# Prefix states ahead of the loop in linear attention, and an additive position bias in softmax attention

**Profile.** The page is one execution under the profiler, slowest core; times in us unless marked ns, Lnnn a source line. Parts: engine busy times, 40 slices in busy tenths (PEclk is TensorE's granted clock), DMA queues, the critical chain, the costliest instruction groups (busy, mean ns, idle before and its releaser), DMA issues.

```text
span 6040.5 us, 44500 instructions; the slowest of 8 cores (6001.4 to 6040.5 us)
## 1 busy us (share of the span) xinstructions
PE 3272.7 (54%) x12082; PEld 1166.4 (19%) x12082; DVE 1968.3 (33%) x2911; ACT 1083.1 (18%) x1034; POOL 160.1 (3%) x204
## 2 busy tenths in 40 slices
PE   6534555555547544444444445441565667675858
PEld 2112222222211201011010110100222223232323
DVE  3683444444414033433334333343010101010103
ACT  1011111111101132222322223220101011111010
POOL 0000000000000000000000000000000000000000
PEclk9665555555578855555555565555787778787867
DMA  2001000000010201010010110000221111111121
GB/s 61 4 9 9 6 6 6 6 6 6 1 14 1 27 8 17 0 17 13 5 17 0 17 17 0 14 6 8 20 19 18 16 23 28 14 28 15 28 31 61
DMA packets 178842, 91.41 MB, mean 15 GB/s; under 512 B 135188, under 2 KB 168340, under 8 KB 178580
## 3 DMA queue, kind: packets, MB, share of 16 engines
q0 software_dynamic: 158080, 70.99, 9.7%
q1 hardware_dynamic: 15586, 17.14, 0.9%
q10 hardware_dynamic: 4932, 0.43, 0.1%
HBM read 150.85 MB, written 8.67 MB: 26 GB/s over the span
## 4 chain that ended last, share of the span: by engine, by line
PE 48%; DVE 20%; ACT 11%; DMA 10%; issue 8%; DVEq 1%; POOLq 0%; ACTq 0%; POOL 0%; SPq 0%
PE psB L924 7%; ACT scratch L906 4%; PE psA L1222 4%; PE psB L1229 4%; PE psA L895 4%; DVE scratch L722 4%; DVE scratch L937 3%; DVE scratch L915 3%; DMA scratch<-rel_stack 2%; PE psA L570 2%; PE psB L1164 2%; PE psA L1256 2%; PE psA L1158 2%; PE psB L1256 2%; DMA scratch<-up_w 2%
## 5 line engine op out<-in xcount | busy, mean ns | idle before, releaser
L924 PE MATMUL psB<-scratch 128*68 128x512 bf16 x1024 | 473.4, 589 | 727.8 <-DVE scratch L915 537.6
L915 DVE TENSOR_TENSOR scratch<-scratch 128x1024 bf16<-128x1024 bf16 x512 | 353.9, 692 | 1050.2 <-ACT scratch L906 1049.9
L906 ACT ACTIVATE scratch<-psA 128x1024 bf16<-128x1024 f32 x512 | 496.8, 1020 | 916.2 <-PE psA L895 916.2
L1222 PE MATMUL psA<-xnT,scratch 128*128 128x512 bf16 x1024 | 435.3, 425 | 166.8 <-DMA scratch<-gate_w 110.4
L1229 PE MATMUL psB<-xnT,scratch 128*128 128x512 bf16 x1024 | 433.7, 424 | 40.1 <-DMA scratch<-up_w 27.0
L1158 PE MATMUL psA<-xnT,scratch 128*128 128x512 bf16 x512 | 215.1, 420 | 263.3 <-DMA scratch<-sgwT 259.4
L924 PEld LDWEIGHTS psB<-scratch 128*68 128x68 bf16 x1024 | 95.9, 141 | 1120.2 <-issue 1119.2
L724 PE MATMUL psB<-scratch,c_onb 1*64 1x256 bf16 x128 | 49.6, 387 | 477.1 <-DVE scratch L722 477.1
L1240 DVE TENSOR_TENSOR scratch<-scratch 128x2048 bf16<-128x2048 bf16 x32 | 39.2, 1226 | 812.7 <-ACT scratch L1238 812.7
L895 PE MATMUL psA<-big,scratch 64*128 64x512 bf16 x1024 | 281.5, 611 | 7.9 <-DVE scratch L951 4.4
L1164 PE MATMUL psB<-xnT,scratch 128*128 128x512 bf16 x512 | 213.5, 417 | 26.1 <-DMA scratch<-suwT 23.6
(11 more groups left out here) (241 smaller groups left out, 4163.8 us busy)
## 6 DMA issues: line engine op xcount, KB each, us to landing
scratch<-rel_stack POOLq DMA_DIRECT2D x16, 992.0 KB, 8.1
scratch<-x SPq DMA_DIRECT2D x16, 512.0 KB, 3.6
scratch<-gate_w POOLq DMA_DIRECT2D x16, 512.0 KB, 6.0
scratch<-up_w POOLq DMA_DIRECT2D x16, 512.0 KB, 7.7
scratch<-down_w POOLq DMA_DIRECT2D x16, 512.0 KB, 13.4
y<-scratch SPq DMA_DIRECT2D x16, 512.0 KB, 2.6
scratch<-WqkvT POOLq DMA_DIRECT2D x24, 256.0 KB, 4.6
scratch<-sgwT POOLq DMA_DIRECT2D x16, 256.0 KB, 4.8
```

The costliest lines, as they stand in the source:

```text
L906: P.op("scalar", lambda eng, ab=ab, sp0=sp0: eng.activation(ab.ap(), psA[:, sp0:sp0 + 1024], AF.Exp), reads=[pk(psA, [sp0 // 512, sp0 // 5 ...
L915: P.op("vector", lambda eng, ab=ab, est=est, f0=f0: eng.tensor_mul(ab.ap(), ab.ap(), est.ap()[:, f0:f0 + 1024]), reads=[ab.keys, est.keys] ...
L924: P.op("tensor", lambda eng, ab=ab, kc=kc, tb=tb, h2=h2, av0=av0: eng.matmul(psB[0:68, av0 + tb * 512: av0 + (tb + 1) * 512], vnat_r[:, kc ...
L1222: P.op("tensor", lambda eng, hc=hc, ci=ci, tb=tb, wge=wge: eng.matmul(psA[:, tb * 512:(tb + 1) * 512], wge.ap().rearrange("p (ci hh) -> p ...
```

**Starting point.**

| what | value |
| --- | --- |
| time, median of 2 runs | 6070.45 us (6021.53 to 6119.37) |
| the profiled execution's own time | 6042.05 us |
| its span (slowest core) | 6040.5 us |
| busy: TensorE, VectorE, ScalarE | 3272.7, 1968.3, 1083.1 us |
| chain that ended last, by engine | PE 48%, DVE 20%, ACT 11%, DMA 10%, issue 8% |
| layer 1's value products L924, x1024 | 473.4 us busy, 589 ns each; PE idle before them 727.8 us |
| layer 1's product with the bias L915, x512 | 353.9 us busy, 692 ns each |
| layer 1's exponential L906, x512 | 496.8 us busy, 1020 ns each |
| bias loads (rel_stack), x16 | 992.0 KB each, 8.1 us from issue to landing |
| granted TensorE clock, 2130 to 4055 us (layer 1's attention) | 0.56, PE busy 918.67 of 1925.00 us |
| granted TensorE clock, 780 to 960 us (layer 0's attention) | 0.62, PE busy 102.47 of 180.00 us |
| layer 0, from one chunk's broadcast matmul L724 to the next | 900.35 to 906.17 us |

**Computes.**

```python
# layer 0, per chunk
ctx_hist = einsum('bhtm,bhmd->bhtd', qp, kv_state)
norm_hist = einsum('bhtm,bhm->bht', qp, k_state)
aw = einsum('bhtm,bhsm->bhts', qp, kp) * mask
out = (ctx_hist + aw @ v_ch) / (norm_hist + aw.sum(-1) + DELTA)[..., None]
kv_state = kv_state + einsum('bhtm,bhtd->bhmd', kp, v_ch)
k_state = k_state + kp.sum(2)
# layer 1
scores = einsum('bhid,bhjd->bhij', q, k) / sqrt(dk)
bias = rel_emb[:, pos[:, None] - pos[None, :] + (L - 1)]
attn = softmax(scores + bias[None], axis=-1)
out = einsum('bhij,bhjd->bhid', attn, v)
```

**Modification.** In layer 0 the running states of all chunks are computed in a loop of their own ahead of the chunk loop, and kept: the matrix states in `kpn_sb`, which is not read any more by then, and the vector states in a new small tile `kststates`, which lies behind `kst_sb` in the same page. The chunk loop reads them and no longer updates the state. In layer 1 the bias table is loaded straight into its tile by the converting DMA, with neither staging nor exponential; a matmul with the identity adds it to the scores in PSUM, and the product on VectorE goes.

```diff
@@ -536,6 +536,7 @@
         nr_sb = ar.sv(512)
         bc_sb = ar.sv(512)
         kst_sb = ar.sv(32)
+        kststates = ar.sv(16, BF16)
         _wo = ar.sv(512, BF16)
         wout = [_wo, _wo]
         bo8 = ar.sv(8)
@@ -658,14 +659,31 @@
...
+            kvst = kpn_sb.ap((0, 64))
+            kstst = kststates.ap((0, 64))
             P.op("vector", lambda eng: eng.memset(kv32.ap((0, 64)), 0.0),
                  reads=[], writes=[kv32.keys], tag=f"l0a_kv0{hp}")
-            P.op("vector", lambda eng: eng.memset(kst32.ap((0, 64)), 0.0),
+            P.op("vector", lambda eng: eng.memset(kst32.ap((0, 64))[:, 0:2], 0.0),
                  reads=[], writes=[kst32.keys], tag=f"l0a_ks0{hp}")
-            P.op("scalar", lambda eng: eng.copy(kvbf.ap((0, 64)), kv32.ap((0, 64))),
-                 reads=[kv32.keys], writes=[kvbf.keys], tag=f"l0a_kvb0{hp}")
-            P.op("scalar", lambda eng: eng.copy(kstbf.ap((0, 64))[:, 0:2], kst32.ap((0, 64))[:, 0:2]),
-                 reads=[kst32.keys], writes=[kstbf.keys], tag=f"l0a_ksb0{hp}")
+            P.op("scalar", lambda eng, kvst=kvst: eng.copy(kvst[:, 0:128], kv32.ap((0, 64))),
+                 reads=[kv32.keys], writes=[kpn_sb.keys], tag=f"pf_pv0{hp}")
+            P.op("scalar", lambda eng, kstst=kstst: eng.copy(kstst[:, 0:2], kst32.ap((0, 64))[:, 0:2]),
+                 reads=[kst32.keys], writes=[kststates.keys], tag=f"pf_ps0{hp}")
+            for ch in range(1, NCH):
+                P.op("vector", lambda eng, ch=ch: eng.tensor_add(
+                    kv32.ap((0, 64)), kv32.ap((0, 64)),
+                    kvch_sb.ap((0, 64))[:, (ch - 1) * 128:ch * 128]),
+                     reads=[kvch_sb.keys, kv32.keys], writes=[kv32.keys], tag=f"pf_kva{hp}_{ch}")
+                P.op("vector", lambda eng, ch=ch: eng.tensor_add(
+                    kst32.ap((0, 64))[:, 0:2], kst32.ap((0, 64))[:, 0:2],
+                    kst_sb.ap((0, 64))[:, (ch - 1) * 2:ch * 2]),
+                     reads=[kst_sb.keys, kst32.keys], writes=[kst32.keys], tag=f"pf_ksa{hp}_{ch}")
+                P.op("scalar", lambda eng, ch=ch, kvst=kvst: eng.copy(
+                    kvst[:, ch * 128:(ch + 1) * 128], kv32.ap((0, 64))),
+                     reads=[kv32.keys], writes=[kpn_sb.keys], tag=f"pf_pv{hp}_{ch}")
+                P.op("scalar", lambda eng, ch=ch, kstst=kstst: eng.copy(
+                    kstst[:, ch * 2:(ch + 1) * 2], kst32.ap((0, 64))[:, 0:2]),
+                     reads=[kst32.keys], writes=[kststates.keys], tag=f"pf_ps{hp}_{ch}")
...
-                        P.op("tensor", lambda eng, h2=h2, ch=ch, cb0=cb0: eng.matmul(
+                        P.op("tensor", lambda eng, h2=h2, ch=ch, cb0=cb0, kvst=kvst: eng.matmul(
                             psA[0:64, cb0 + h2 * 128: cb0 + (h2 + 1) * 128],
-                            kvbf_r[:, h2 * 64:(h2 + 1) * 64],
+                            kvst[:, ch * 128 + h2 * 64: ch * 128 + (h2 + 1) * 64],
                             qp_r[:, h2 * 2048 + ch * 128: h2 * 2048 + (ch + 1) * 128],
                             start=True, stop=False),
-                             reads=[kvbf.keys, qp_sb.keys], writes=[pk(psA, [cb0 // 512])],
+                             reads=[kpn_sb.keys, qp_sb.keys], writes=[pk(psA, [cb0 // 512])],
                              tag=f"pf_cxh{hp}_{ch}_{h2}")
...
-                        P.op("tensor", lambda eng, h2=h2, ch=ch, nb0=nb0: eng.matmul(
+                        P.op("tensor", lambda eng, h2=h2, ch=ch, nb0=nb0, kstst=kstst: eng.matmul(
                             psA[0:1, nb0 + h2 * 128: nb0 + (h2 + 1) * 128],
-                            kstbf_r[:, h2:h2 + 1],
+                            kstst[:, ch * 2 + h2: ch * 2 + h2 + 1],
                             qp_r[:, h2 * 2048 + ch * 128: h2 * 2048 + (ch + 1) * 128],
                             start=True, stop=False),
-                             reads=[kstbf.keys, qp_sb.keys], writes=[pk(psA, [nb0 // 512])],
+                             reads=[kststates.keys, qp_sb.keys], writes=[pk(psA, [nb0 // 512])],
                              tag=f"pf_nh{hp}_{ch}_{h2}")
...
-                if ch < NCH - 1:
-                    P.op("vector", lambda eng, ch=ch: eng.tensor_add(
-                        kv32.ap((0, 64)), kv32.ap((0, 64)),
-                        kvch_sb.ap((0, 64))[:, ch * 128:(ch + 1) * 128]),
-                         reads=[kvch_sb.keys, kv32.keys], writes=[kv32.keys], tag=f"pf_kva{hp}_{ch}")
-                    P.op("vector", lambda eng, ch=ch: eng.tensor_add(
-                        kst32.ap((0, 64))[:, 0:2], kst32.ap((0, 64))[:, 0:2],
-                        kst_sb.ap((0, 64))[:, ch * 2:(ch + 1) * 2]),
-                         reads=[kst_sb.keys, kst32.keys], writes=[kst32.keys], tag=f"pf_ksa{hp}_{ch}")
-                    P.op("scalar", lambda eng: eng.copy(kvbf.ap((0, 64)), kv32.ap((0, 64))),
-                         reads=[kv32.keys], writes=[kvbf.keys], tag=f"pf_kvb{hp}_{ch}")
-                    P.op("scalar", lambda eng: eng.copy(kstbf_r[:, 0:2], kst32.ap((0, 64))[:, 0:2]),
-                         reads=[kst32.keys], writes=[kstbf.keys], tag=f"pf_ksb{hp}_{ch}")
...
-            stks = []
             for h2 in range(2):
                 h = 2 * hp + h2
                 est = expstk[h2]
-                stk_view = stk_bf.ap().bitcast(BF16)[:, 0:NF]
-                P.dma("gpsimd", out=stk_view, in_=Hd["rel_stack"].ap()[h],
-                      reads=[Hd["rel_stack"]], writes=[stk_bf.keys], tag=f"l1a_stk{h}")
-                P.op("scalar", lambda eng, est=est, stk_view=stk_view: eng.activation(
-                    est.ap(), stk_view, AF.Exp),
-                     reads=[stk_bf.keys], writes=[est.keys], tag=f"l1a_estk{h}")
+                P.dma("gpsimd", out=est.ap(), in_=Hd["rel_stack"].ap()[h],
+                      reads=[Hd["rel_stack"]], writes=[est.keys], tag=f"l1a_stk{h}")
             for qh in range(2):
                 q0 = qh * 1024
                 for kc in range(NCH):
@@ -891,14 +891,22 @@
                         h = 2 * hp + h2
                         r0, r1 = h2 * 64, h2 * 64 + 64
                         sp0 = h2 * 1024
+                        est = expstk[h2]
+                        f0 = 1920 - kc * 128 + q0
                         for tb in range(2):
                             P.op("tensor", lambda eng, kc=kc, sp0=sp0, tb=tb, r0=r0, r1=r1, q0=q0, hp=hp: eng.matmul(
                                 psA[:, sp0 + tb * 512: sp0 + (tb + 1) * 512],
                                 kTp.ap()[r0:r1, kc * 128:(kc + 1) * 128],
                                 big0[r0:r1, hp, q0 + tb * 512: q0 + (tb + 1) * 512],
-                                start=True, stop=True),
+                                start=True, stop=False),
                                  reads=[kTp.keys, big0], writes=[pk(psA, [sp0 // 512 + tb])],
                                  tag=f"l1a_s{h}_{qh}_{kc}_{tb}")
+                            P.op("tensor", lambda eng, sp0=sp0, tb=tb, est=est, f0=f0: eng.matmul(
+                                psA[:, sp0 + tb * 512: sp0 + (tb + 1) * 512],
+                                ident_bf[:], est.ap()[:, f0 + tb * 512: f0 + (tb + 1) * 512],
+                                start=False, stop=True),
+                                 reads=[est.keys, ident_bf], writes=[pk(psA, [sp0 // 512 + tb])],
+                                 tag=f"l1a_sb{h}_{qh}_{kc}_{tb}")
                     for h2 in range(2):
                         h = 2 * hp + h2
                         sp0 = h2 * 1024
@@ -907,15 +915,6 @@
                             ab.ap(), psA[:, sp0:sp0 + 1024], AF.Exp),
                              reads=[pk(psA, [sp0 // 512, sp0 // 512 + 1])],
                              writes=[ab.keys], tag=f"l1a_ex{h}_{qh}_{kc}")
-                    for h2 in range(2):
-                        h = 2 * hp + h2
-                        ab = attn_bf[h2]
-                        est = expstk[h2]
-                        f0 = 1920 - kc * 128 + q0
-                        P.op("vector", lambda eng, ab=ab, est=est, f0=f0: eng.tensor_mul(
-                            ab.ap(), ab.ap(), est.ap()[:, f0:f0 + 1024]),
-                             reads=[ab.keys, est.keys], writes=[ab.keys],
-                             tag=f"l1a_bm{h}_{qh}_{kc}")
                     for h2 in range(2):
                         h = 2 * hp + h2
                         ab = attn_bf[h2]
```

**Forecast.** The prediction took layer 1's attention step as a serial chain of matmuls, exponentials, multiplication and value products. Its terms, 370 - 80 + 70 - 50 = 310 us off 6070, gave 5760 us, range 5640 to 6060.

**Effect.** Run time went up by 6.0%.

The changed kernel takes 6397.12 us (median of 11 runs, 6389.33 to 6494.06) against 6082.05 us (median of 10 runs) for the kernel before: a ratio of 1.0598, 95% interval 1.055 to 1.0646. The profiled execution took 6414.88 us.

What follows compares the result with a forecast made beforehand.

Steps and rivals of the forecast that it cites:

- The step of layer 1: Layer 1's attention: a step falls from 5.04 to 3.6 us at a lifted clock; 256 steps save about 370 us.
- The rival that it named: Layer 1's attention: clock stays low, a step lasts 5.7 us, 256 steps cost 170 us, kernel 6220 us; chance 0.15.
- The slow starts: Layer 1's attention: the first steps after each reciprocal run at the low clock, taking back some 80 us.
- The bias loads: Layer 1, from first load's issue to first exponential, 23.75 us before: 9 us per head pair, saving about 70 us.
- Layer 0: Layer 0's attention: state update moved ahead costs 166 us, chunk loop saves 118 us; net loss about 50 us.
- The wait that it named: Layer 0's chunk loop: normalizer's matmuls wait for the broadcast copy in a shared page; a chunk takes about 4.9 us.

**Why the prediction was wrong.**

It forecast 5760 us by a faster layer 1; the kernel took 6397.12 us. Its parts, one by one:

**The step of layer 1: the part that failed.** The prediction said that a step of the softmax attention (5.04 us in the rows that it read, 4.91 us on average) would become 3.6 us, with matmuls at 0.22 us spacing, because the fuller queue would lift TensorE's clock from the 0.56 of that stage. A step takes 6.49 us. The queue did become fuller, 92.26 busy of 98.50 us in one loop, but the clock did not rise: it was 0.50, the low level of 1.2 GHz, in all 16 loops, where the kernel before had 0.52 to 0.60.

The cause is the order in which matmuls over 64 rows (scores of one head) and over 128 rows (identity times bias) alternate. A step has eight changes of the row count, with the one from the value products (128 rows) to the next scores; with the four scores first and the four identity matmuls behind them it has two. At each change the next weight load does not run under the matmul before it, so that these matmuls start 0.54 us apart where two of equal rows start 0.43 us apart at the same clock; the two heads' score matmuls, four within 1.04 us before, no longer overlap; and the clock stays low. With the same instructions, the scores first and the identity matmuls behind them, the kernel took 5766.31 us and a step 3.91 us, with the clock at 0.92 to 0.98 in its 16 loops: 631 us less by order alone. With 128 rows in every matmul, order unchanged, it took 5681.14 us; with 64 rows in every score and identity matmul, order unchanged, 5738.35 us in its profiled execution. So it is neither the four matmuls more, nor their number of rows, nor the alternation of two operations, but the change of the row count between neighbours. Nor is it that a score and its identity matmul add into the same PSUM bank one behind the other: with 128 rows in every matmul they still did, at a spacing of 0.22 us.

How much of this is stalls and how much is clock can be read where a kernel ran at either level. With 64 rows in every score and identity matmul a step took 5.03 us at the low clock and 3.74 us at the high one; the changed kernel's took 6.63 us at the low one. So of 2.9 us about 1.6 us is the changes with the lost overlap of the two heads, and 1.3 us is the clock.

**The rival that it named.** The low clock was the prediction's strongest way to the other side, priced at 5.7 us for a step and 6220 us in all. It reckoned 0.43 us for each of eight matmuls ahead of the second exponential, 3.4 us; at 0.54 us each they took 4.3 us, since the 0.11 us of each change was missing, and that is the way from 5.7 to 6.6 us. The sign of the failure was seen, with a chance of 0.15; its size was not, nor that the order of the matmuls decides the clock.

The page "TensorEngine Tiling (Array Packing)" of the Trainium skill says under Key Properties that a change of the tiling mode, other than a change of tile, drains TensorE. The traces fit it: 0.54 us where the row count changes, 0.43 us where it doesn't, both at the low clock. With that sentence the alternation could have been noticed in the diff.

**The slow starts.** The prediction took 80 us off its gain for steps at the low clock behind each reciprocal. In the changed kernel every step was at the low clock, so the term had no place. With the scores first the kernel took 5766.31 us, close to the forecast 5760, but by other sizes: a step at the high clock took 3.85 us instead of 3.6, and the slow starts cost little: the second loop of each pass, which begins behind the reciprocals of the first, took between 59.9 and 61.3 us at a clock of 0.94 to 0.98.

**The bias loads.** Predicted as 9 us per head pair, about 70 us; the time outside the steps fell by 74 us. The mechanism is right, and the agreement of the numbers is partly luck. From the loads' issue to the first exponential it went from 23.75 to 11.45 us in one pass, and over the 8 passes it fell by 103 us; the rest of the time outside the steps grew by 29 us.

**Layer 0.** Predicted as a net loss of about 50 us, since the moved state update stays serial and the loop shrinks by less than its price. Its passes took 45.5 us more, and that part alone made the kernel 1.0055 of before (1.0001 to 1.0108). The wait that it named, of the normalizer's matmul for the copy of the broadcast, is in the trace. Right, with two sizes off: a state step took 1.20 us in place of 1.38, and a chunk 5.03 us in place of 4.9.

**The sum** of the two traces: +404 us for the steps, -74 us for the rest of layer 1's passes, +45.5 us for layer 0, and -3 us for the rest of the program, 373 us between the profiled spans (6040.5 and 6413.3).

**What to carry to other kernels.**

Sort TensorE's work by the rows it contracts over: all matmuls of one row count, then all of the other. The same eight matmuls in a step took 1.59 us sorted, at the high clock, and 4.39 us alternating, at the low one, and the kernel 5766.31 in place of 6397.12 us. Before counting on a higher clock from a busier TensorE, look at whether the loads run under the matmuls in the timeline: in the changed kernel a matmul's record begins together with that of its own weight load of 0.10 us, so "busy" counts time in which the weights are still being loaded.

**What the runs showed of the hardware.**

- The busy share of the records doesn't tell the clock. One loop with changing rows was 94% busy (92.26 of 98.50 us) at 0.50; one with the score matmuls first was 70% busy (40.07 of 57.00 us) at 0.99. The page "TensorE: Matmul & The Clock Gate" of the Trainium skill says in its Part 1 that the clock follows how busy TensorE has been; as the records count busy, these two loops don't agree with it. Whether the stalls at the changes hold the clock down stays open.
- Not every change keeps the clock low: with four changes in a step in place of eight the clock over layer 1's passes was 0.80, and the kernel took 5883.27 us.
- A change of the row count cost about 0.11 us at either clock (0.54 against 0.43 us for one spacing at the low one, 0.54 against 0.43 us for a pair of spacings at the high one). At the low clock a step with four changes took 6.2 us and one with eight 6.6 us.
- The product on VectorE kept the clock low as well. Two kernels differ inside layer 1's steps by that product alone: the changed kernel without its identity matmuls, and the one in which only layer 0 was changed. Without the product the clock in the loops was 0.74 to 0.91 and a step took 3.74 us, with it 0.52 to 0.61 and 4.93 us. That is more than the product's 0.69 us and the hop to it.
